# A state-space layer on 8 cores: u times B as TensorE products with diagonal matrices that DMAs lay out

## The chip, the cores and the metric

The kernel runs on the 8 cores of one Trainium2 chip. Each core has TensorE (matrix products into PSUM, recorded as PE, its loads of weights as PEld), VectorE (DVE), ScalarE (ACT), GpSimd (POOL) and SyncE (SP), which here only issues DMAs. The metric is the device time in microseconds of the slowest core.

## The reference

A layer norm of x (4 sequences of 1024 tokens, width 256), then a selective state-space layer and a small quantised linear layer on the same normalised tokens, both added to x. What is cut: the layer norm, the convolution, the linear layer, the gate.

```python
delta = softplus(einsum('bld,ed->ble', xc, Wd) + bd)
Bm = einsum('bld,nd->bln', xc, Wb)          # 16 states
Cm = einsum('bld,nd->bln', xc, Wc)
def step(h, inputs):
    dt, bt, ct, xt_ = inputs
    decay = exp(A[None] * dt[:, :, None])
    inp = dt[:, :, None] * xt_[:, :, None] * bt[:, None, :]
    h = decay * h + inp
    y = einsum('bdn,bn->bd', h, ct)
    return (h, y)
```

With u = dt * x the input of state n is u * B_n: a vector over channels times one number for each token.

## The kernel before

A core takes one half of a sequence: 512 tokens (MAIN), and for the second halves the 512 tokens ahead of them (PREFIX), from which only the state at the boundary is wanted. A tile is 128 partitions. Most data lie with channels on partitions (2 halves of 128 channels) and 512 tokens along a row. Numbers that belong to a token (B, C) can be applied as a scale only where tokens lie on partitions, so the kernel keeps a turned copy of u, `u_tok` (4 tiles of 128 tokens x 256 channels).

The time goes into a loop over 16 states n. For each:

- ScalarE computes the decays of both halves, `exponentials` (L448, 128x1024), four slots ahead at most, and after the transposes of the previous state multiplies the turned states by C, `times_c` (L456, four tiles).
- GpSimd multiplies the prefix's decays by u, `times_u_halves` (L339).
- u times B of the main tokens is made in token layout, four tiles of 128x256 a state, in a ring of `TOKS` = 3: most tiles by GpSimd (`times_b`, L345), zero, one or two by ScalarE (`times_b_last`, L466, split by `tiles_of_act`). State 0 is made otherwise, by VectorE.
- TensorE turns these tiles back to channels on partitions with eight transposes into one of two PSUM banks (`turn_ub`, L827), spreads B of the prefix over partitions (`fill_b`, four transposes, L799), turns the states into token layout (`turn_states`, eight transposes, L862), and turns the products with C back while summing them (`sum_states`, eight transposes, L872).
- VectorE forms the starting state of each half (`start_state`, L647) and runs the recurrence over 512 tokens (`scan`, L663), which reads u times B from PSUM.

The order on each engine is written out by hand, with semaphores between engines. In iteration n of TensorE's loop: wait for scan (n, 0), `turn_ub(n+1, 0)`, wait for scan (n, 1), `turn_ub(n+1, 1)`, `sum_states(n-2)`, `fill_b(n+2)`, for four values of n a tile of the linear layer (`linear`, L850), `turn_states(n)`. `fill_b(n+2)` waits for both starting states of n+1, `turn_states(n)` for the products with C of n-1. VectorE takes in turn both starting states and both scans of a state. On ScalarE, `times_c` of a state is followed by two exponentials of a later one. On GpSimd `times_b(n)` is followed by `times_u_halves(n)`. After the last state, line 532 on ScalarE, line 399 on GpSimd, lines 741 and 743 on VectorE, the output projection (L881) and the stores follow.

SP issues the loads at the start (nine DMAs, L269 to L278) and then only waits for the output tiles. Before the loop, `bc_tok` (B and C in token layout) is copied from PSUM by VectorE (L710), from the projection `project_bc`; the other small projection is `project_prefix_b`.

Of the kernel before, what the change touches and what calls it, by code (L numbers as in the profile page):

```python
# [14 lines left out]
P = 128  # L15
# [6 lines left out]
def build_program(L, D, STATE, TAPS, RANK):  # L22
# [9 lines left out]
    HIST = 3  # L32
    TOKS = 3
    RING = 2
# [7 lines left out]
    def dram(name, shape, kind="ExternalInput"):  # L42
        return nc.dram_tensor(name, shape, F32, kind=kind).ap()
# [9 lines left out]
    bias_in = dram("bias", [1, 2 * D])  # L53
    out = dram("out", [P, TT, D], "ExternalOutput")

    with ExitStack() as ctx:
# [3 lines left out]
        def sem(name):  # L60
            return ctx.enter_context(nc.semaphore(name))
# [39 lines left out]
        exps = sb("exps", [P, SLOTS, HALVES, 2, T])  # L101
        ub_tok = sb("ub_tok", [P, TOKS, TT, D])
        hist = sb("hist", [P, HIST, HALVES, T])
# [90 lines left out]
        ub_first = sem("ub_first")  # L194
        ub_pool = sem("ub_pool")
        ub_act = sem("ub_act")
        ub_turned = sem("ub_turned")
# [52 lines left out]

        def ub_tok_slot(n):
            return ub_tok[:, n % TOKS]

        def tiles_of_act(n):

            return 2 if n == 1 else 0 if n % 4 == 1 else 1


        acts_up_to = lambda n: sum(tiles_of_act(k) > 0 for k in range(1, n + 1))

# [5 lines left out]
        def _(sp):  # L266
            lower, first = slice(0, P // 2), slice(0, PAIRS)
            for j in range(PAIRS):
# [8 lines left out]
                         ).then_inc(bias_loaded, 16)  # L277
            sp.dma_start(WoT[:], wo_in).then_inc(wo_loaded, 16)  # L278
            first_tile = 0
            for n, tiles in enumerate(OUT_TILES):  # L280
# [7 lines left out]
        def _(pool):  # L288
# [12 lines left out]
            nc.gpsimd.memset(xn[:, PREFIX, :, T:T + PAD], 0.0)  # L301
            nc.gpsimd.memset(steps[:, :, PREFIX, 0:1], 0.0).then_inc(zeros_set, 1)
            pool.wait_ge(zeros_set, 1)

# [35 lines left out]

            def times_b(n):
                if n - TOKS >= 1:
                    pool.wait_ge(ub_turned, HALVES * (n - TOKS))
                for tt in range(TT - tiles_of_act(n)):
                    ins = nc.gpsimd.tensor_scalar(ub_tok_slot(n)[:, tt], u_tok[:, tt], bc_tok[:, tt, n:n + 1], 0.0,  # L345
                                                  ALU.mult, ALU.add)
                ins.then_inc(ub_pool, 1)

            for c in (PREFIX, MAIN):
# [30 lines left out]
            for h in range(HALVES):  # L380
                times_u(1, h)
            pool.wait_ge(bc_ready, 1)
            pool.wait_ge(u_tok_ready, PAIRS)
            times_b(1)
            for n in range(2, STATE):
                times_b(n)
                if n < LAST:
                    times_u_halves(n)
            for h in range(HALVES):
# [14 lines left out]
        def _(act):  # L404
# [54 lines left out]

            def times_b_last(n):  # L460
                if tiles_of_act(n) == 0:
                    return
                if n - TOKS >= 1:
                    act.wait_ge(ub_turned, HALVES * (n - TOKS))
                for tt in range(TT - tiles_of_act(n), TT):
                    ins = nc.scalar.activation(ub_tok_slot(n)[:, tt], u_tok[:, tt], ACT.Identity,  # L466
                                               scale=bc_tok[:, tt, n:n + 1])
                ins.then_inc(ub_act, 1)

            act.wait_ge(zeros_set, 1)  # L470
# [39 lines left out]
            for j in range(PAIRS):  # L510
                nc.scalar.copy(u_tok[:, 2 * j:2 * j + 2].rearrange("p t d -> p (t d)"), banks[:, 4 + j]
                               ).then_inc(u_tok_ready, 1)
            act.wait_ge(u_tok_ready, PAIRS)
            act.wait_ge(bc_ready, 1)
            times_b_last(1)
            for h in range(HALVES):
                exponentials(2, h)
            times_b_last(2)
            for h in range(HALVES):
                exponentials(3, h)  # L520
            times_b_last(3)
            act.wait_ge(bg_halved, 1)
# [4 lines left out]
            for n in range(1, STATE):  # L527

                times_c(n - 1, 0)
                if n == LAST:  # L530
                    act.wait_ge(c_last_done, 1)
                    nc.scalar.copy(c_last[:], b_ps).then_inc(c_last_ready, 1)
                times_c(n - 1, 1)
                if n + 3 < STATE:
                    for h in range(HALVES):
                        exponentials(n + 3, h)
                    times_b_last(n + 3)
                if n == 7:
                    act.wait_ge(linear_done, 1)
                    nc.scalar.copy(linear_sb[:], linear_ps).then_inc(linear_copied, 1)  # L540
# [216 lines left out]
        def _(pe):  # L757
# [62 lines left out]
            def turn_ub(n, h):  # L820
                i = HALVES * n + h
                pe.wait_ge(ub_pool, n)
                pe.wait_ge(ub_act, acts_up_to(n))

                pe.wait_ge(scanned, i - RING + 1)
                for tt in range(TT):
                    ins = nc.tensor.transpose(ub_ps(i)[:, tt * P:(tt + 1) * P],  # L827
                                              ub_tok_slot(n)[:, tt, h * P:(h + 1) * P], ident[:])
                ins.then_inc(ub_turned, 1)
# [189 lines left out]
```

## Time and profile before

| | us |
|---|---|
| median of 3 runs | 105.57 |
| lowest, highest | 105.30, 105.64 |
| the profiled execution, device time | 105.14 |
| its span on the slowest core (core 5) | 103.3 |
| spans of the eight cores | 101.9 to 103.3 |

The span is from the first to the last instruction of a core; device time adds what lies around it. The page of the profile gives the busy time of each engine, the span in 40 slices and the costliest groups of instructions; the trace also gives a timeline by engine, windows, waits and DMA issues. A timeline row gives the start and the time until the end of a group of instructions of one line; since TensorE's instructions are pipelined, the pace of a run of them is read from one start to the next, not from the lengths. The granted clock of TensorE stands in a window's row as a share of 2.4 GHz: 1.00 there is 2.4 GHz, 0.50 is 1.2 GHz.

### The profile page before, as it was taken

The page shows a single profiled execution, that of the slowest core. Times are in us where ns is not written, and L with a number is a line of the kernel's source. Part 1 is how long each engine was busy: PE and PEld are TensorE (multiplying, and loading weights), DVE is VectorE, ACT ScalarE, POOL GpSimd, SP SyncE. Part 2 cuts the span into 40 slices and gives each one's busy share as a digit, 9 for nine tenths or more (in the row PEclk, how much of TensorE's full clock was granted, in tenths as well). Part 3 has the DMA queues.
Part 4 walks back from the last instruction along what each step waited for, and adds up shares of the span by engine and source line. Part 5 has one row for each costly group of instructions (what it writes and reads, how often), then busy time and mean ns, then how long its engine had stood idle before and what let it go on. Part 6 is the DMA issues. An engine that isn't in the chain of part 4 may idle for free.

```text
span 103.3 us, 2411 instructions; the slowest of 8 cores (101.9 to 103.3 us)
## 1 busy us (share of the span) xinstructions
PE 90.7 (88%) x588; PEld 70.0 (68%) x588; DVE 87.6 (85%) x162; ACT 81.9 (79%) x145; POOL 80.3 (78%) x111
## 2 busy tenths in 40 slices
PE   3994869989999999489889999999999998999790
PEld 1341536334899448269779999889999876888560
DVE  0247787999996999999999989999999989995771
ACT  0511995749999999999999999999999999948000
POOL 3032486883799999999999999999999999962800
PEclk9999999999976999999999999999999999999999
DMA  0969700000000000000000000000000000000005
GB/s 10 193 150 327 266 29 3 0 3 3 6 0 0 0 0 0 0 0 6 3 0 0 3 6 0 0 0 0 6 3 0 0 0 3 6 0 0 0 0 203
DMA packets 1948, 3.18 MB, mean 31 GB/s; under 512 B 256, under 2 KB 640, under 8 KB 1936
## 3 DMA queue, kind: packets, MB, share of 16 engines
q1 hardware_dynamic: 1488, 2.39, 8.6%
q10 hardware_dynamic: 448, 0.65, 2.3%
q8 instruction: 5, 0.08, 0.3%
q14 instruction: 7, 0.06, 0.2%
HBM read 2.51 MB, written 0.52 MB: 29 GB/s over the span
## 4 chain that ended last, share of the span: by engine, by line
PE 42%; POOL 21%; issue 14%; DMA 7%; ACT 6%; DVE 6%; ACTq 1%; POOLq 0%; DVEq 0%
PE banks L827 10%; PE banks L862 10%; PE banks L872 9%; POOL exps L339 9%; DMA consts_sb<-consts 7%; POOL ub_tok L345 7%; PE banks L799 4%; PE banks L881 4%; PE banks L850 3%; DVE banks L602 2%; POOL u L369 2%; POOL exps L334 2%; POOL q_val L376 2%; DVE acc L583 1%; ACTq L407 1%
## 5 line engine op out<-in xcount | busy, mean ns | idle before, releaser
L663 DVE TENSOR_TENSOR_SCAN hist<-exps,h,banks 128x512 f32<-128x512 f32 (+1 forms) x32 | 38.2, 1235 | 0.5 <-PE banks L827 0.3
L448 ACT ACTIVATE exps<-steps,a_col 128x1024 f32<-128x1024 f32 x32 | 35.7, 1200 | 0.0
L339 POOL TENSOR_TENSOR exps<-exps,u 128x1024 f32<-128x1024 f32 x13 | 30.7, 2365 | 0.3 <-ACT exps L448 0.2
L456 ACT ACTIVATE hc_tok<-banks,bc_tok 128x256 f32<-128x256 f32 x60 | 24.3, 532 | 1.9 <-PE banks L862 1.8
L345 POOL TENSOR_SCALAR ub_tok<-u_tok,bc_tok 128x256 f32<-128x256 f32 x47 | 21.6, 473 | 0.0
L647 DVE SCALAR_TENSOR_TENSOR exps<-exps,banks 128x512 f32<-128x512 f32 x32 | 20.6, 679 | 1.1 <-POOL exps L339 0.8
L827 PE MATMUL banks<-consts_sb,ub_tok 128*128 128x128 f32 x120 | 17.5, 276 | 2.8 <-POOL ub_tok L345 1.3
L827 PEld LDWEIGHTS banks<-consts_sb,ub_tok 128*128 128x128 f32 x120 | 13.0, 141 | 5.7 <-issue 5.5
L862 PE MATMUL banks<-consts_sb,hist 128*128 128x128 f32 x120 | 16.3, 274 | 0.3
L872 PE MATMUL banks<-consts_sb,hc_tok 128*128 128x128 f32 x120 | 15.6, 273 | 0.3 <-ACT hc_tok L456 0.3
L862 PEld LDWEIGHTS banks<-consts_sb,hist 128*128 128x128 f32 x120 | 13.5, 141 | 1.7 <-issue 0.9
L872 PEld LDWEIGHTS banks<-consts_sb,hc_tok 128*128 128x128 f32 x120 | 13.5, 141 | 0.5 <-issue 0.5
L799 PE MATMUL banks<-consts_sb,bp_tok 128*128 128x128 f32 x64 | 10.1, 283 | 1.0 <-DVE exps L647 0.9
L889 PE MATMUL banks<-warm 128*128 128x512 bf16 x28 | 8.3, 460 | 1.7 <-POOL warm L296 1.7
L799 PEld LDWEIGHTS banks<-consts_sb,bp_tok 128*128 128x128 f32 x64 | 7.6, 142 | 2.4 <-issue 2.4
L308 POOL TENSOR_TENSOR rstd<-var_eps,minus_half 128x2 f32<-128x2 f32 x4 | 2.8, 695 | 8.1 <-DVE neg_mean L571 8.1
L778 PE MATMUL banks<-xc,WdT 128*128 128x512 f32 x16 | 7.3, 601 | 0.5 <-ACT xc L436 0.4
L334 POOL TENSOR_TENSOR exps<-exps,u 128x512 f32<-128x512 f32 x6 | 7.7, 1300 | 0.0
L562 DVE BATCH_NORM_STATS2 stats<-x_tok 128x6 f32<-128x256 f32 x8 | 3.0, 417 | 5.3 <-DMA x_tok<-x 5.3
L466 ACT ACTIVATE ub_tok<-u_tok,bc_tok 128x256 f32<-128x256 f32 x13 | 7.1, 556 | 0.1
L889 PEld LDWEIGHTS banks<-warm 128*128 128x128 bf16 x28 | 3.1, 114 | 6.0 <-issue 4.2
L778 PEld LDWEIGHTS banks<-xc,WdT 128*128 128x128 f32 x16 | 2.9, 189 | 4.9 <-issue 4.8
(105 smaller groups left out, 119.6 us busy)
## 6 DMA issues: line engine op xcount, KB each, us to landing
x_tok<-x SPq DMA_DIRECT2D x2, 128.0 KB, 3.0
x_tok<-x ACTq DMA_DIRECT2D x2, 128.0 KB, 4.8
x_tok<-x SPq DMA_DIRECT2D x1, 256.0 KB, 6.4
kern_sb<-kern SPq DMA_DIRECT2D x1, 256.0 KB, 7.7
x_tok<-x ACTq DMA_DIRECT2D x1, 256.0 KB, 8.2
WdT<-wd_t SPq DMA_DIRECT2D x1, 256.0 KB, 8.2
WgT<-wg_t SPq DMA_DIRECT2D x1, 256.0 KB, 8.6
bias_sb<-bias SPq DMA_DIRECT2D x1, 256.0 KB, 8.8
```

The source lines that it names most:

```text
L339: nc.gpsimd.tensor_tensor(eu, eu, u[:, PREFIX], ALU.mult).then_inc(eu_ready, HALVES)
L345: ins = nc.gpsimd.tensor_scalar(ub_tok_slot(n)[:, tt], u_tok[:, tt], bc_tok[:, tt, n:n + 1], 0.0, ALU.mult, ALU.add)
L448: nc.scalar.activation(slot(n)[:, h], steps[:, h], ACT.Exp, scale=a_col[:, h, n:n + 1]).then_inc(exps_ready, 1)
L456: ins = nc.scalar.activation(hc_tok[:, n % 2, tt], hT_ps[:, tt], ACT.Identity, scale=bc_tok[:, tt, STATE + n:STATE + n + 1])
L647: nc.vector.scalar_tensor_tensor(out=eu, in0=eu, scalar=1.0, in1=b_ps, op0=ALU.mult, op1=ALU.mult, accum_out=h0[:, n, h:h + 1]).then_inc(h ...
L663: nc.vector.tensor_tensor_scan(hist_slot(n)[:, h, tok], slot(n)[:, h, MAIN, tok], ub_ps(i)[:, tok], start, ALU.mult, ALU.add).then_inc(sca ...
L778: ins = nc.tensor.matmul(delta_ps(c, e), WdT[:, h, e * P:(e + 1) * P], xc[:, c, h], start=(h == 1), stop=(h == 0))
L799: ins = nc.tensor.transpose(to[:, tt * P:(tt + 1) * P], tok[:, tt, n:n + 1].broadcast_to([P, P]), ident[:])
L827: ins = nc.tensor.transpose(ub_ps(i)[:, tt * P:(tt + 1) * P], ub_tok_slot(n)[:, tt, h * P:(h + 1) * P], ident[:])
L862: ins = nc.tensor.transpose(hT_ps[:, tt, h * P:(h + 1) * P], hist_slot(n)[:, h, tt * P:(tt + 1) * P], ident[:])
L872: ins = nc.tensor.matmul(y_ps(j)[:, h, t * P:(t + 1) * P], hc_tok[:, n % 2, 2 * j + t, h * P:(h + 1) * P], ident[:], is_transpose=True, st ...
L889: nc.tensor.matmul(warm_ps, warm[:, 0:P], warm[:], start=True, stop=True)
```

## The change

The product of u_tok and B moves from GpSimd and ScalarE into TensorE. Where a tile of u times B was made in token layout and then transposed, TensorE now multiplies the tile of `u_tok` (128 tokens x 128 channels) by a 128x128 matrix that has B of state n for the 128 tokens on its diagonal; the product is u times B with channels on partitions. `turn_ub` has the same eight instructions in the program, now as products rather than transposes.

The diagonal matrices come from DMAs on SP. A DRAM tensor `images` has four slots, each for the four token tiles of a state (256 KB). All four are set to zero at the start from a cleared `b_diag` in SBUF (GpSimd clears it, SP stores it). Then for each state one DMA (`lay_out`) writes 512 single elements of `bc_tok` onto the diagonals of an image, and another loads the image into one of four slots of `b_diag`. On SP the order is `lay_out(1)`, `lay_out(2)`, and then for each n: wait for the slot's `turn_ub`, wait for image n, load n, `lay_out(n+2)` (which waits for the load of state n-2). ScalarE's exponentials of states 2 and 3 stand one behind the other ahead of its wait for `bc_tok`; GpSimd runs the products `times_u_halves` one behind the other.

```diff
-    TOKS = 3
+    DIAGS = 4
+    images = dram("images", [DIAGS, P, TT, P], "Internal")
-        ub_tok = sb("ub_tok", [P, TOKS, TT, D])
+        b_diag = sb("b_diag", [P, DIAGS, TT, P])
+        def on_diagonals(n):
+            return bass.AP(images.tensor, n % DIAGS * P * TT * P, [[TT * P + 1, P], [P, TT], [1, 1]])
@@ sync
+            sp.wait_ge(diags_zero, 1)
+            sp.dma_start(images.rearrange("s p t k -> p s (t k)"), b_diag[:].rearrange("p s t k -> p s (t k)")
+                         ).then_inc(images_zero, 16)
+            def lay_out(n):
+                if n - DIAGS >= 1:
+                    sp.wait_ge(diag_made[n % DIAGS], 16 * ((n - 1) // DIAGS))
+                sp.dma_start(on_diagonals(n), bc_tok[:, :, n:n + 1],
+                             allow_slow_non_contiguous=True).then_inc(image_made[n % DIAGS], 16)
+            sp.wait_ge(images_zero, 16)
+            sp.wait_ge(bc_ready, 1)
+            lay_out(1)
+            lay_out(2)
+            for n in range(1, STATE):
+                if n - DIAGS >= 1:
+                    sp.wait_ge(ub_turned, HALVES * (n - DIAGS))
+                sp.wait_ge(image_made[n % DIAGS], 16 * ((n - 1) // DIAGS + 1))
+                sp.dma_start(diag_slot(n), image(n)).then_inc(diag_made[n % DIAGS], 16)
+                if n + 2 < STATE:
+                    lay_out(n + 2)
@@ gpsimd
+            nc.gpsimd.memset(b_diag[:], 0.0).then_inc(diags_zero, 1)
-            times_b(1)
-            for n in range(2, STATE):
-                times_b(n)
-                if n < LAST:
-                    times_u_halves(n)
+            for n in range(2, LAST):
+                times_u_halves(n)
@@ scalar
-            times_b_last(1)
-            for h in range(HALVES):
-                exponentials(2, h)
-            times_b_last(2)
-            for h in range(HALVES):
-                exponentials(3, h)
-            times_b_last(3)
+            for n in (2, 3):
+                for h in range(HALVES):
+                    exponentials(n, h)
+            act.wait_ge(bc_ready, 1)
...
-                    times_b_last(n + 3)
@@ tensor
-                pe.wait_ge(ub_pool, n)
-                pe.wait_ge(ub_act, acts_up_to(n))
+                pe.wait_ge(diag_made[n % DIAGS], 16 * ((n - 1) // DIAGS + 1))
+                pe.wait_ge(u_tok_ready, PAIRS)
                 pe.wait_ge(scanned, i - RING + 1)
                 for tt in range(TT):
-                    ins = nc.tensor.transpose(ub_ps(i)[:, tt * P:(tt + 1) * P],
-                                              ub_tok_slot(n)[:, tt, h * P:(h + 1) * P], ident[:])
+                    ins = nc.tensor.matmul(ub_ps(i)[:, tt * P:(tt + 1) * P], u_tok[:, tt, h * P:(h + 1) * P],
+                                           diag_slot(n)[:, tt], start=True, stop=True)
                 ins.then_inc(ub_turned, 1)
```

## Rows read from the trace of the kernel before

**Rows 1.** The page, busy time by engine, with share of the span and instructions
```profile
PE 90.7 (88%) x588; PEld 70.0 (68%) x588; DVE 87.6 (85%) x162; ACT 81.9 (79%) x145; POOL 80.3 (78%) x111
```

**Rows 2.** Windows of core 5: busy us (x instructions) of each engine, granted clock, DMA
```profile
57.00:67.00 10.00, 9.94 (x88) 9.57 (x87) 9.71 (x18) 10.00 (x19) 10.00 (x11) 1.00 0.01 2
```

**Rows 3.** Waits from 44.3 to 92.6 us, one row: total, times, longest
```profile
DVE exps L647 <- POOL exps L339: 0.8, 3, 0.5
```

**Rows 4.** Timeline of VectorE: start, us, engine, line, operation, count
```profile
39.45 2.45 DVE L663 TENSOR_TENSOR_SCAN hist<-exps,h,banks 128x512 f32<-128x512 f32 x2
...
46.03 0.67 DVE L647 SCALAR_TENSOR_TENSOR exps<-exps,banks 128x512 f32<-128x512 f32 x1
...
47.22 2.45 DVE L663 TENSOR_TENSOR_SCAN hist<-exps,h,banks 128x512 f32<-128x512 f32 x2
49.59 0.67 DVE L647 SCALAR_TENSOR_TENSOR exps<-exps,banks 128x512 f32<-128x512 f32 x1
```

**Rows 5.** Timeline of ScalarE
```profile
47.08 2.21 ACT L448 ACTIVATE exps<-steps,a_col 128x1024 f32<-128x1024 f32 x2
...
50.58 2.24 ACT L448 ACTIVATE exps<-steps,a_col 128x1024 f32<-128x1024 f32 x2
```

**Rows 6.** Timeline of GpSimd
```profile
50.00 2.37 POOL L339 TENSOR_TENSOR exps<-exps,u 128x1024 f32<-128x1024 f32 x1
...
53.71 2.36 POOL L339 TENSOR_TENSOR exps<-exps,u 128x1024 f32<-128x1024 f32 x1
```

**Rows 7.** Timeline of TensorE (matmuls), a stretch with no gap
```profile
57.30 1.04 PE L827 MATMUL banks<-consts_sb,ub_tok 128*128 128x128 f32 x8
58.18 1.04 PE L872 MATMUL banks<-consts_sb,hc_tok 128*128 128x128 f32 x8
59.05 0.60 PE L799 MATMUL banks<-consts_sb,bp_tok 128*128 128x128 f32 x4
59.49 1.03 PE L850 MATMUL banks<-Wff,xn 128*128 128x256 f32 x4
60.35 1.04 PE L862 MATMUL banks<-consts_sb,hist 128*128 128x128 f32 x8
```

**Rows 8.** Timeline of TensorE: the two projections with few columns
```profile
26.38 1.87 PE L793 MATMUL banks<-consts_sb,xc 128*128 128x32 f32 x16
28.08 2.31 PE L786 MATMUL banks<-consts_sb,xc 128*128 128x16 f32 x16
```

**Rows 9.** Windows of line 786 on TensorE: busy, granted clock, DMA share, GB/s
```profile
29.50:30.00 0.50, 0.50 (x4) 0.50 0.00 0
```

**Rows 10.** Timeline of TensorE: loop start, first full state, last transposes of states
```profile
38.56 1.09 PE L827 MATMUL banks<-consts_sb,ub_tok 128*128 128x128 f32 x8
...
44.35 1.04 PE L862 MATMUL banks<-consts_sb,hist 128*128 128x128 f32 x8
...
92.58 1.04 PE L862 MATMUL banks<-consts_sb,hist 128*128 128x128 f32 x8
```

**Rows 11.** Timeline of VectorE: B and C copied
```profile
28.68 0.27 DVE L710 COPY bc_tok<-banks 128x128 f32<-128x128 f32 x1
```

**Rows 12.** The page, DMA queues: packets, MB, share of 16 engines
```profile
q1 hardware_dynamic: 1488, 2.39, 8.6%
```

**Rows 13.** The DMA view, issues: count, KB each, median us to landing
```profile
x_tok<-x SPq DMA_DIRECT2D x2, 128.0 KB, 3.0
...
WoT<-wo_t SPq DMA_DIRECT2D x1, 256.0 KB, 8.3
out<-xn_tok SPq DMA_DIRECT2D x1, 256.0 KB, 2.1
```

**Rows 14.** Timeline of GpSimd at the start
```profile
1.06 0.52 POOL L296 MEMSET warm<- 128x512 bf16 x1 [0.38 <-POOLq L23]
...
6.16 0.71 POOL L308 TENSOR_TENSOR rstd<-var_eps,minus_half 128x2 f32<-128x2 f32 x1 [4.36 <-DVE neg_mean L571]
```

**Rows 15.** Windows: DMA share and GB/s after the loads
```profile
14.00:20.00 6.00, 5.90 (x21) 3.09 (x22) 4.83 (x9) 4.70 (x10) 4.23 (x15) 1.00 0.00 1
```

More of the change, by code:

```diff
@@ L194, in build_program @@
         ub_first = sem("ub_first")
-        ub_pool = sem("ub_pool")
-        ub_act = sem("ub_act")
+        diags_zero = sem("diags_zero")
+        images_zero = sem("images_zero")
+        image_made = [sem(f"image_made{i}") for i in range(DIAGS)]
+        diag_made = [sem(f"diag_made{i}") for i in range(DIAGS)]
         ub_turned = sem("ub_turned")
@@ L249, in hist_slot, with diag_slot, image @@
             return hist[:, n % HIST]
[L251 to L259, printed above, removed]
+        def diag_slot(n):
+            return b_diag[:, n % DIAGS]
+        def on_diagonals(n):
+            return bass.AP(images.tensor, n % DIAGS * P * TT * P, [[TT * P + 1, P], [P, TT], [1, 1]])
+        def image(n):
+            return images[n % DIAGS]
         s0, s_lo, s_res, s_all, s_q, s_inv, ns_hi, ns_lo, s_neg = (sc[:, i:i + 1] for i in range(9))
@@ L339, in times_u_halves @@
                 nc.gpsimd.tensor_tensor(eu, eu, u[:, PREFIX], ALU.mult).then_inc(eu_ready, HALVES)
[L341 to L347, printed above, removed]
             for c in (PREFIX, MAIN):
@@ L381, in _ @@
                 times_u(1, h)
-            pool.wait_ge(bc_ready, 1)
-            pool.wait_ge(u_tok_ready, PAIRS)
-            times_b(1)
-            for n in range(2, STATE):
-                times_b(n)
-                if n < LAST:
-                    times_u_halves(n)
+            for n in range(2, LAST):
+                times_u_halves(n)
             for h in range(HALVES):
@@ L458, in times_c @@
                 ins.then_inc(hc_ready, 1)
[L460 to L468, printed above, removed]
             act.wait_ge(zeros_set, 1)
@@ L512, in _ @@
                                ).then_inc(u_tok_ready, 1)
-            act.wait_ge(u_tok_ready, PAIRS)
+            for n in (2, 3):
+                for h in range(HALVES):
+                    exponentials(n, h)
             act.wait_ge(bc_ready, 1)
-            times_b_last(1)
-            for h in range(HALVES):
-                exponentials(2, h)
-            times_b_last(2)
-            for h in range(HALVES):
-                exponentials(3, h)
-            times_b_last(3)
             act.wait_ge(bg_halved, 1)
```

## The prediction

> **What bounds the kernel now.** I read four views, in this order. The page's busy times [rows 1] say only that four engines lie between 78% and 88%, so the bound has to be found inside the loop over the 16 states, from 38.6 us to 93.5 us. The window 57 to 67 us [rows 2] shows TensorE, ScalarE and GpSimd busy for practically all of it and VectorE for 9.71 of 10 us, and the waits [rows 3] are tiny: everything is near its limit together. So I read what one state costs on each engine from the timelines.
>
> VectorE: from one state's first start to the next is 49.59 - 46.03 = 3.56 us [rows 4], without idle time (two starting states and two scans; two scans take 2.45). ScalarE: two exponentials and four products with C take 50.58 - 47.08 = 3.50 us in a state in which it has no tile of u times B [rows 5]; a tile adds some 0.4 (four of hc_tok take 3.50 less the exponentials' 2.1, so 0.35 each). GpSimd: one product of 2.36 and three tiles of u times B, 53.71 - 50.00 = 3.71 us [rows 6]. TensorE in a stretch without a gap [rows 7]: eight transposes from 57.30 to 58.18 (0.88), eight from 58.18 to 59.05 (0.87), four from 59.05 to 59.49 (0.44), so 0.109 us each. A plain state has 28 of them, 28 x 0.109 = 3.05 us. Four states also have a tile of the linear part, four records of 256 columns from 59.49 to 60.35, 0.86 us.
>
> From the transposes of state 1 at 44.35 to those of state 14 at 92.58 are 13 states in 48.23 us [rows 10], 3.71 each: between VectorE's 3.56 and what GpSimd with ScalarE and linear tiles need. TensorE has about half a microsecond of slack in a plain state.
>
> **What the change removes.** GpSimd loses its three or four tiles a state and needs 2.36 us, ScalarE loses its tile and needs 3.50. If nothing else changed, VectorE would set 3.56 us, and 13 states would take 46.3: a gain of 48.2 - 46.3 = 1.9 us and no more.
>
> **What it adds on TensorE.** Each of the eight transposes of ub_tok becomes a real product of a 128x128 tile of u_tok with 128 columns. Such a float32 product is recorded twice where a transpose is recorded once: the two products of a linear tile are the four records of rows 7, and the eight of each small projection are sixteen [rows 8]. No row has a run of 128-column ones, so I bound a record from two sides. By the columns streamed: 256 columns take 0.86/4 = 0.215 us, so 128 take 0.107. By the loading of weights, which the few columns of a projection can't hide: line 793 begins 16 records in 1.87 less the length of one, about 0.276 (the usual length of such a record), so 15 intervals in 1.59, 0.106 each. Line 786 took (2.31 - 0.26)/15 = 0.137, but the granted clock halved within it, to 0.50 [rows 9]; I keep that as the far end. The two near ones agree with each other and with a transpose, which also loads 128 columns of weights for 128 columns streamed, so I take 0.109 a record. Then 8 products cost 16 x 0.109 = 1.74 us in place of 0.87, and a plain state on TensorE costs 36 x 0.109 = 3.92 us, more than VectorE's 3.56. TensorE becomes the bound.
>
> One rule speaks for a larger cost. The rows show no more than a factor of two between a product and a transpose. The Trainium skill, TensorE: Matmul & The Clock Gate, section Terms, calls the transpose mode four times faster for float32. By that a product would take 4 x 0.109 = 0.44 us and a state 5.7; by the rows it is half that, and the rows stand nearer. It is rival 4 below.
>
> The sum from 44.35 on, one state to the next: 13 x 3.92 + 4 x 0.86 = 54.4 us against 48.2, **+6.2 us**. Nothing gives it back: turn_ub of a state needs the scans of the state before, which VectorE, at 1.22 us a scan and started as soon as its bank is filled, ends over 1 us before TensorE comes to them in a period of 3.92, and the last scans need ub of state 15, which TensorE delivers 0.87 + 0.87 us (a sum and the states' transposes) ahead of the end of the last transposes of states; the tail behind these is the same work as before. At 44.35 itself I expect no shift: until there VectorE is the bound (its scans of state 1 run from 39.45 [rows 4]), and TensorE's longer turn_ub of states 1 and 2 only pushes against VectorE's own pace: from 38.56, two turn_ub pairs, a fill and the transposes of state 0 are 1.74 + 0.44 + 0.87 + 1.74 = 4.8 us, to 43.4, before TensorE needs the starting state that held it until 43.9. At most 0.4 of it shows, or is given back.
>
> **What it adds on the queues.** (a) Clearing b_diag on GpSimd: 2048 elements at the rate of `warm`, 512 in 0.52 us [rows 14], is about 2.1 us. GpSimd is idle for 4.36 us until 6.16 right behind it: no cost; it would cost what exceeds 4.3. (b) The store of 1 MB of zeros, queued on SP behind WoT, which lands about 14.4 us: at four times a 256 KB store's 2.1 us it is done before 23, and the DMA engines are idle from 14 to 20 us [rows 13, 15]. The first user waits until 28.9: no cost. SP has nothing behind it but this.
> (c) Per state, 512 elements of 4 bytes into the image, then 256 KB back. SP itself waits for each, in this order: load n waits for image n, then lay_out(n+2) waits for load n-2; only the output stores are behind them. A load: between 2.1 us (store) and 8.3 (WoT in the crowd of the start), nearest to the uncrowded 3.0 of the first loads [rows 13]. A layout: at least 2 us, as any small transfer; above that, 32 elements on each of the 16 DMA engines. One packet of the large queue took 0.086 x 16 x 103.3 / 1488 = 0.095 us [rows 12]; 32 of them are 3.1 us. I take 5 us, bounds 2 and, at three times a packet's price, 11. Two layouts are in flight, so SP's period is (layout + about 1 of issuing and waiting)/2 = 3 us, under TensorE's 3.92. It falls behind TensorE only if a layout takes over about 7 us (28.95 + 0.5 + L + 3 for the first diagonal and seven times L + 1 for the fifteenth are then past 96).
> The first diagonal: bc_tok is ready at 28.95 [rows 11], + 0.5 + 5 + 3 = 37.4, before TensorE's 38.56 [rows 10]. Its cover is 1.1 us; a slower layout shows one for one up to the 7 us, though TensorE's 0.4 and the later gaps take some of it.
>
> What an element costs there has a page too: the Trainium skill, DMA: Bandwidth & Descriptors, sections Specifications and Rules for kernel authors, says that a non-contiguous last dimension becomes one descriptor per element, and that transfers under 512 bytes make the engine read, modify and write. No row here shows either; it is the direction of rival 2.
>
> **The rivals.**
> 1. Forecast, TensorE is the bound at 3.9 us a state: the profiled 105.14 + 6.2 = 111.3 us, less some 0.2 of slack early and plus 0.1 or so of median over profiled execution (105.57 against 105.14, but within their scatter): 111.2. Its own range is 109.5 to 113. Chance 0.62.
> 2. The diagonals come late: layouts over 7 us. At 8 us SP's period is 4.5: diagonal 15 comes seven pairs of 9 us after diagonal 1 (28.95 + 0.5 + 8 + 3 = 40.4), at 103.4, where TensorE would want it at about 96 (the end of the last transposes, 99.3, less twice 1.74); that is 119 us. At 7.5 it is 115, at 10 about 135. For it: nothing in the trace is an element-wise transfer, and the two waits are in series. Against: 7 us would be 0.16 us an element beyond the fixed 2. Chance 0.20, half of it under 118.
> 3. A record costs 0.137 (line 786's pace): 28 x 0.109 less 8 x 0.109 plus 16 x 0.137 = 4.37 a state, 13 x 4.37 + 3.4 - 48.2 = +12.0: 117 us. Against it is line 793. Chance 0.07.
> 4. A product costs four transposes: 2.18 + 8 x 0.44 = 5.7 a state, 13 x 5.7 + 3.4 - 48.2 = +29: 134 us. Chance 0.03.
> 5. Faster: products hide one of their two records behind the other's weights, so that TensorE stays under VectorE's 3.56. It decides at 20 x 0.109 + 16r = 3.56, r = 0.086 us a record. Then the gain of the relieved GpSimd stays, 105.14 - 1.9 = 103.2 us. Against it: no row has a record of 128 columns or of 128 loaded weights under 0.106. Chance 0.06; with r between 0.086 and 0.096 it would be near no change, chance 0.02.
>
> **How the numbers follow.** The time is that of case 1, 111.2 us. The range 108.0 to 118.0 holds case 1, case 3 and half of case 2. Faster by over 0.3% (about what a measurement of this kernel tells from no change): 0.06. Within it: 0.02. Slower: 0.92.
>
> **What would show it.** Right: TensorE's line of turn_ub with 240 records at 0.109 start to start, no idle time of TensorE from 45 to 99 us, VectorE idle some 0.3 us a state and released by turn_ub's matmuls, GpSimd idle for a third of the loop. If TensorE waits for a DMA of b_diag, it is case 2: the landing time of `images<-bc_tok` is the number to read. If TensorE's eight products take more than 1.9 us from first to last start, cases 3 or 4. If VectorE is never released by TensorE, case 5.

## The result and the profile after

The changed kernel takes 114.48 us (median of 4, 113.02 to 123.69) against 105.60 (4 runs of before): a ratio of 1.076, interval 1.064 to 1.088. Ratios are taken over undisturbed runs alone, here two of the four: the others have one die at a lower clock, or lie more than 1.5% above the fastest run of their kernel, as the profiled execution of 114.97 us does, and where no ratio is given below there were too few undisturbed runs. Timed once more beside the experiments it takes 112.34 us, ratio 1.063 (1.052 to 1.073). It is slower, as forecast, and both times lie in the range of 108 to 118; the forecast value of 111.2 is 1.1 and 3.3 us too low. Only the second time lies in the 109.5 to 113 that the prediction gave its own case; the first lies above it, in the part of the range that was there for late diagonals and for dearer records, and neither of these came.

The page after, for its slowest core; its first two fences answer to [rows 1] and, with the landing times, to [rows 13].

```profile
PE 104.3 (92%) x708; PEld 85.6 (76%) x708; DVE 87.7 (77%) x162; ACT 77.9 (69%) x132; POOL 60.9 (54%) x65
...
PEclk9999656999976999999999999999999999999999
...
L662 DVE TENSOR_TENSOR_SCAN hist<-exps,h,banks 128x512 f32<-128x512 f32 (+1 forms) x32 | 38.3, 1234 | 7.7 <-PE banks L826 7.3
L367 POOL TENSOR_TENSOR exps<-exps,u 128x1024 f32<-128x1024 f32 x13 | 30.7, 2365 | 24.4 <-ACT exps L463 24.4
...
L471 ACT ACTIVATE hc_tok<-banks,bc_tok 128x256 f32<-128x256 f32 x60 | 23.7, 477 | 13.3 <-PE banks L861 13.3
L826 PE MATMUL banks<-b_diag,u_tok 128*128 128x128 f32 x240 | 29.8, 276 | 0.1
L826 PEld LDWEIGHTS banks<-b_diag,u_tok 128*128 128x128 f32 x240 | 28.1, 192 | 0.8 <-issue 0.8
```

TensorE is at 92%, GpSimd has fallen from 78% to 54%. The groups show who now waits for whom: the scans on VectorE waited 7.3 us for the products (L826), `times_c` on ScalarE 13.3 us for the turned states (L861), GpSimd 24.4 us for ScalarE. VectorE's share of this, some 0.5 us a state, and GpSimd's, over two fifths of the loop, are above the 0.3 us and the third that were forecast. TensorE itself was idle for only 0.1 us before the products. There are 240 records of line 826 where there were 120.

DMA issues of the changed kernel: KB each and the median from issue to landing.

```profile
b_diag<-images SPq DMA_DIRECT2D x15, 256.0 KB, 3.8
images<-b_diag SPq DMA_DIRECT2D x1, 1024.0 KB, 11.1
...
WoT<-wo_t SPq DMA_DIRECT2D x1, 256.0 KB, 9.4
...
images<-bc_tok SPq DMA_DIRECT2D x15, 2.0 KB, 4.0
```

A layout lands 4.0 us after its issue and a load 3.8; nothing on TensorE waits for either. The timeline of TensorE in a stretch that answers to [rows 7]:

```profile
47.54 1.04 PE L861 MATMUL banks<-consts_sb,hist 128*128 128x128 f32 x8
48.59 2.30 PE L826 MATMUL banks<-b_diag,u_tok 128*128 128x128 f32 x16
...
52.91 1.95 PE L826 MATMUL banks<-b_diag,u_tok 128*128 128x128 f32 x16
54.70 1.04 PE L871 MATMUL banks<-consts_sb,hc_tok 128*128 128x128 f32 x8
55.57 0.60 PE L798 MATMUL banks<-consts_sb,bp_tok 128*128 128x128 f32 x4
56.01 1.04 PE L861 MATMUL banks<-consts_sb,hist 128*128 128x128 f32 x8
56.88 1.95 PE L826 MATMUL banks<-b_diag,u_tok 128*128 128x128 f32 x16
```

Sixteen records from 52.91 to 54.70 are 1.79 us, 0.112 each, and the period is 56.88 - 52.91 = 3.97 us. There is no gap from 48.6 us to the last transposes of states:

```profile
102.71 1.04 PE L861 MATMUL banks<-consts_sb,hist 128*128 128x128 f32 x8
```

From the transposes of state 1 to these is 102.71 - 47.54 = 55.17 us, where [rows 10] had 48.23. Taken apart, the 10.1 us between the two spans (113.4 and 103.3; the device times differ by 9.8) are +6.9 in these 13 states, +3.2 ahead of them (47.54 against 44.35), and nothing behind (10.7 us from the last transposes to the end of the span in both).

The windows of this core (busy us and instructions of PE, PEld, DVE, ACT and POOL, then the granted clock, DMA share, GB/s) show where its late start is from:

```profile
11.00:20.00 9.00, 8.29 (x29) 4.68 (x29) 5.98 (x18) 5.50 (x15) 4.53 (x11) 0.62 0.45 175
34.00:39.00 5.00, 5.00 (x19) 3.45 (x18) 4.45 (x7) 5.00 (x7) 4.96 (x4) 0.81 0.58 65
62.00:72.00 10.00, 10.00 (x89) 9.85 (x89) 7.60 (x13) 8.48 (x17) 5.05 (x3) 1.00 0.22 55
```

In two stretches ahead of the loop the granted clock is 0.62 and 0.81 on average, that is at 1.2 GHz for part of them. Three of the four cores with a clock of 1.00 throughout began state 1 at 42.40 to 42.87 us. The clock is not all of it: the fourth, core 7, began at 43.89, and its layer norm began on the last tiles of x at 12.28 us, 1.3 later than on core 0, which is all that it is behind core 0 at the loop. On core 1 these tiles came later still. The same instructions on core 1, then on core 0:

```profile
12.76 0.75 DVE L561 BATCH_NORM_STATS2 stats<-x_tok 128x6 f32<-128x256 f32 x2 [0.40 <-DMA x_tok<-x]
```
```profile
10.94 0.75 DVE L561 BATCH_NORM_STATS2 stats<-x_tok 128x6 f32<-128x256 f32 x2 [0.46 <-DMA x_tok<-x]
```

So 1.8 of the 5.0 us between these two cores were there by then, and the rest came in the stretches at the lower clock and behind them. Late starts are the part that the sum did not have, and they come back below.

### The profile page after: what moved, and what is told of

It reads as the page before. It is cut to its first block, busy times and chain, and to the rows that moved or that the text cites. A ratio compares the mean times of both kernels' runs of the same rounds, so it can differ in the third digit from the quotient of the medians.

```text
span 113.4 us, 2639 instructions; the slowest of 8 cores (108.3 to 113.4 us)
## 1 busy us (share of the span) xinstructions
PE 104.3 (92%) x708; PEld 85.6 (76%) x708; DVE 87.7 (77%) x162; ACT 77.9 (69%) x132; POOL 60.9 (54%) x65
## 2 busy tenths in 40 slices
DMA packets 12558, 8.22 MB, mean 72 GB/s; under 512 B 8432, under 2 KB 8816, under 8 KB 12544
## 4 chain that ended last, share of the span: by engine, by line
PE 75%; DMA 7%; issue 5%; DVE 4%; ACT 3%; ACTq 1%; POOL 1%; DVEq 0%; POOLq 0%
PE banks L826 23%; PE banks L861 10%; PE banks L871 10%; PE banks L798 7%; DMA consts_sb<-consts 7%; PE banks L770 3%; PE banks L880 3%; PE banks L777 3%; PE banks L849 3%; PE banks L832 3%; PE banks L758 2%; PE banks L785 2%; PE banks L792 2%; PE banks L814 1%; ACTq L422 1%
## 5 line engine op out<-in xcount | busy, mean ns | idle before, releaser
L367 POOL TENSOR_TENSOR exps<-exps,u 128x1024 f32<-128x1024 f32 x13 | 30.7, 2365 | 24.4 <-ACT exps L463 24.4
L463 ACT ACTIVATE exps<-steps,a_col 128x1024 f32<-128x1024 f32 x32 | 35.0, 1158 | 0.0
L471 ACT ACTIVATE hc_tok<-banks,bc_tok 128x256 f32<-128x256 f32 x60 | 23.7, 477 | 13.3 <-PE banks L861 13.3
L826 PE MATMUL banks<-b_diag,u_tok 128*128 128x128 f32 x240 | 29.8, 276 | 0.1
L826 PEld LDWEIGHTS banks<-b_diag,u_tok 128*128 128x128 f32 x240 | 28.1, 192 | 0.8 <-issue 0.8
L861 PE MATMUL banks<-consts_sb,hist 128*128 128x128 f32 x120 | 15.6, 273 | 0.0
L861 PEld LDWEIGHTS banks<-consts_sb,hist 128*128 128x128 f32 x120 | 13.7, 141 | 0.4
L798 PE MATMUL banks<-consts_sb,bp_tok 128*128 128x128 f32 x64 | 10.1, 283 | 0.4 <-DVE exps L646 0.4
L770 PE MATMUL banks<-xn,taps 128*128 128x512 f32 x8 | 5.8, 843 | 0.6 <-ACT xn L441 0.6
L414 POOL TENSOR_TENSOR hc_last<-hist,c_last 128x256 f32<-128x256 f32 x4 | 2.8, 727 | 6.6 <-ACT c_last L532 6.6
## 6 DMA issues: line engine op xcount, KB each, us to landing
images<-b_diag SPq DMA_DIRECT2D x1, 1024.0 KB, 11.1
```

The source lines that it names most:

```text
L367: nc.gpsimd.tensor_tensor(eu, eu, u[:, PREFIX], ALU.mult).then_inc(eu_ready, HALVES)
L463: nc.scalar.activation(slot(n)[:, h], steps[:, h], ACT.Exp, scale=a_col[:, h, n:n + 1]).then_inc(exps_ready, 1)
L471: ins = nc.scalar.activation(hc_tok[:, n % 2, tt], hT_ps[:, tt], ACT.Identity, scale=bc_tok[:, tt, STATE + n:STATE + n + 1])
L770: ins = nc.tensor.matmul(conv_ps, taps[:, k], conv_tokens(PREFIX, 0, k), start=(k == 0), stop=(k == PAD))
L798: ins = nc.tensor.transpose(to[:, tt * P:(tt + 1) * P], tok[:, tt, n:n + 1].broadcast_to([P, P]), ident[:])
L826: ins = nc.tensor.matmul(ub_ps(i)[:, tt * P:(tt + 1) * P], u_tok[:, tt, h * P:(h + 1) * P], diag_slot(n)[:, tt], start=True, stop=True)
```

## The experiments

Each was run against the kernel before on the same chip. Theory A is that of the forecast: TensorE, with 16 records in the place of 8, bounds the loop. Theory B: the DMAs of the diagonals, by their latency or traffic, hold the loop back. A third question is where the surplus over the sum comes from.

**The changed kernel again.** No edit.

> The changed kernel once more, beside the others. Theory A (TensorE's products bound the loop) and theory B (the DMAs of the diagonals, or their traffic, hold it back) both expect what was measured, 1.07 to 1.08 of before, 113 to 114.5 us; the steady state of TensorE is 3.97 us a state.

As both theories expected: ratio 1.063 (1.052 to 1.073), 112.34 us. All eight cores have 55.16 or 55.17 us between the transposes of state 1 and those of state 14.

**Only four diagonals laid out and loaded.**

```diff
-            for n in range(1, STATE):
-                if n - DIAGS >= 1:
-                    sp.wait_ge(ub_turned, HALVES * (n - DIAGS))
+            for n in range(1, DIAGS + 1):
...
-                if n + 2 < STATE:
+                if n + 2 <= DIAGS:
                     lay_out(n + 2)
```

> SP lays out and loads only the diagonals of states 1 to 4; the later states use those four again, so the output lacks their own B. From about 48 us on no DMA runs. Theory A: no change, within 0.7 us of the changed kernel, 3.97 us a state on TensorE. Theory B: without the traffic the loop comes back to before's pace, 106 to 108 us.

113.13 us, ratio 1.068 (1.057 to 1.079). The loop is again 55.17 us on every core, although from slice 16 on the page's two rows of 40 slices show hardly any traffic, 0 to 6 GB/s, until the stores:

```profile
DMA  0989930000109750000000000000000000000005
GB/s 31 165 181 351 398 145 3 3 3 6 1 2 155 69 150 0 6 0 3 0 6 0 0 3 0 6 0 0 0 3 6 0 0 0 0 6 0 3 0 187
```

Theory B is out for the loop: its traffic costs nothing.

**The products alone, in the kernel before.**

```diff
-                    ins = nc.tensor.transpose(ub_ps(i)[:, tt * P:(tt + 1) * P],
-                                              ub_tok_slot(n)[:, tt, h * P:(h + 1) * P], ident[:])
+                    ins = nc.tensor.matmul(ub_ps(i)[:, tt * P:(tt + 1) * P],
+                                           ub_tok_slot(n)[:, tt, h * P:(h + 1) * P], ident[:],
+                                           start=True, stop=True)
```

> The kernel before with one edit: turn_ub multiplies the tiles of ub_tok by the identity as a real float32 product, where it transposed them; no diagonals, no new DMAs, GpSimd and ScalarE still make u times B. Theory A: TensorE needs 3.97 us a state, so 13 states and four linear tiles take 55.2 us in place of 48.2: 112.5 us, up to 114 where GpSimd's 3.7 to 4.2 us comes on top. Theory B: 105.6 to 107.

111.92 us, ratio 1.060 (1.050 to 1.069), and 55.16 to 55.17 us of loop on all cores. One edit, without diagonals, DMAs or relief of another engine, gives the whole loss. GpSimd's tiles do not come on top, which the expectation allowed for: at 3.97 us a state TensorE is slower than they are.

**The change without the products.**

```diff
-                    ins = nc.tensor.matmul(ub_ps(i)[:, tt * P:(tt + 1) * P], u_tok[:, tt, h * P:(h + 1) * P],
-                                           diag_slot(n)[:, tt], start=True, stop=True)
+                    ins = nc.tensor.transpose(ub_ps(i)[:, tt * P:(tt + 1) * P],
+                                              u_tok[:, tt, h * P:(h + 1) * P], ident[:])
```

> The changed kernel with transposes of u_tok in the place of the products; all layouts and loads still run and are still waited for, but B is left out of u times B for states 1 to 15. Theory A: TensorE falls to 3.05 us a state, VectorE bounds at 3.56: 1.9 us less than before in the loop, 103.7 us, plus up to 1.5 us if the start is later than before's. Theory B: stays at 110 or more.

Median 104.26 us, where the kernel before took 105.85 beside it; the profiled execution 104.57, no ratio. The loop is 46.93 to 46.95 us on all cores, with all DMAs running. VectorE sets it; starting states and scans of two states of this kernel:

```profile
69.46 0.68 DVE L646 SCALAR_TENSOR_TENSOR exps<-exps,banks 128x512 f32<-128x512 f32 x1
...
70.07 2.45 DVE L662 TENSOR_TENSOR_SCAN hist<-exps,h,banks 128x512 f32<-128x512 f32 x2
72.43 0.66 DVE L646 SCALAR_TENSOR_TENSOR exps<-exps,banks 128x512 f32<-128x512 f32 x1
...
73.02 0.69 DVE L646 SCALAR_TENSOR_TENSOR exps<-exps,banks 128x512 f32<-128x512 f32 x1
...
73.64 2.45 DVE L662 TENSOR_TENSOR_SCAN hist<-exps,h,banks 128x512 f32<-128x512 f32 x2
76.01 0.66 DVE L646 SCALAR_TENSOR_TENSOR exps<-exps,banks 128x512 f32<-128x512 f32 x1
```

76.01 - 72.43 = 3.58 us a state. So in the loop the relief of GpSimd and ScalarE is worth 48.23 - 46.94 = 1.3 us on the core of the rows, of the 1.9 that the sum gave as the most. On the cores of the kernel before that start early the loop takes up to 49.45 us, and there the relief is worth 2.5, more than that most.

**Half of the products.** The kernel before, with products by the identity for the first channel half and transposes for the second.

```diff
+                    to, tile = ub_ps(i)[:, tt * P:(tt + 1) * P], ub_tok_slot(n)[:, tt, h * P:(h + 1) * P]
+                    ins = (nc.tensor.matmul(to, tile, ident[:], start=True, stop=True) if h == 0
+                           else nc.tensor.transpose(to, tile, ident[:]))
```

> The kernel before with real products by the identity for the first channel half of u times B and transposes for the second. TensorE needs 24 x 0.109 + 8 x 0.112 = 3.51 us in a plain state, just under VectorE's 3.56 and before's own 3.71. Theory A with a threshold: 13 x 3.51 + 3.44 = 49.1 us against 48.2, so 0.5 to 2 us over before, 106 to 107.8. Rival, that each product costs its own surplus wherever it stands: half of the full kernel's 6 us, 109.

Ratio 1.0075 (1.0027 to 1.012); the loop is 49.31 to 49.37 us on all cores, where TensorE's own sum was 49.1. That is also what the early cores of the kernel before take (49.4). Half of the products cost 0.75%, all of them 6%: the price has a threshold, TensorE's distance to the others' pace.

**Half of the columns.** As the products alone, but each streams 64 columns.

```diff
-                    ins = nc.tensor.matmul(ub_ps(i)[:, tt * P:(tt + 1) * P],
-                                           ub_tok_slot(n)[:, tt, h * P:(h + 1) * P], ident[:],
+                    ins = nc.tensor.matmul(ub_ps(i)[:, tt * P:tt * P + P // 2],
+                                           ub_tok_slot(n)[:, tt, h * P:(h + 1) * P], ident[:, 0:P // 2],
                                            start=True, stop=True)
```

> The kernel before with real products by the identity, as in e3_products_alone, but each streams only 64 of the 128 columns; the other 64 tokens of every 128 are left out of u times B. The question is what the 0.112 us of a record are made of. If the 128 columns streamed set it, a record falls towards 0.06 us, 16 of them to about 1 us, TensorE needs 3.2 us a state and the time is before's, 105.5 to 106.5. If the loading of 128 weight columns sets it (0.106 in the small projections), 16 records still take 1.7 to 1.8 us and the time stays at 111.3 to 112.3.

The profiled execution takes 111.98 us, and the timeline of TensorE shows why:

```profile
50.24 1.90 PE L827 MATMUL banks<-consts_sb,ub_tok 128*128 128x64 f32 x16
51.97 1.04 PE L873 MATMUL banks<-consts_sb,hc_tok 128*128 128x128 f32 x8
52.85 0.60 PE L799 MATMUL banks<-consts_sb,bp_tok 128*128 128x128 f32 x4
53.29 1.04 PE L863 MATMUL banks<-consts_sb,hist 128*128 128x128 f32 x8
54.16 1.90 PE L827 MATMUL banks<-consts_sb,ub_tok 128*128 128x64 f32 x16
```

Sixteen records take 51.97 - 50.24 = 1.73 us, 0.108 each, against 0.112 with twice the columns; the loop is 54.55 us on seven cores. Streaming is not what a record costs here. What is left does not depend on the columns streamed: the loading of the 128 weight columns, as the expectation has it, or another cost that every record has. In all of these records the weights have 128 columns, so the runs do not tell the two apart.

**One layout in flight.**

```diff
-            lay_out(1)
-            lay_out(2)
+            lay_out(1)
...
-                if n + 2 < STATE:
-                    lay_out(n + 2)
+                if n + 1 < STATE:
+                    lay_out(n + 1)
```

> The changed kernel with one layout in flight instead of two: SP lays out n+1 (not n+2) behind the load of n. A layout lands 4.0 us after its issue and SP needs about 0.6 more a state, so SP's period is 4.6 to 4.9 us, above TensorE's 3.97 with its linear tiles (4.2 on average). Theory A, by which the diagonals arrive in time in the changed kernel but would not at such a period: diagonal 15 arrives about 73 us after bc_tok is ready where TensorE wants it at 68.6, so 4 to 5 us more than the changed kernel, 116 to 118 us, with TensorE waiting for the loads of b_diag. Rival: four slots of look-ahead absorb it and the time is that of the changed kernel, 112 to 114.

Ratio 1.069 (1.061 to 1.078, from two runs), profiled 112.6 us, loop 55.17 us: no effect. The expectation of 4 to 5 us more took the first profile's 4.0 us for a layout. Here a layout, with a load beside it, lands in 3.4 us and a load in 2.9, and SP issued its loads 3.9 us apart on average (31.10 to 85.15 for fifteen), below TensorE's 55.17/13 = 4.24, so the diagonals still kept up.

**Nothing in flight at once.** In addition SP waits for the load of n before it lays out n+1.

```diff
+                    sp.wait_ge(diag_made[n % DIAGS], 16 * ((n - 1) // DIAGS + 1))
+                    lay_out(n + 1)
```

> The changed kernel with nothing in flight at once on SP: it lays out n+1 only when the load of n has landed. With 3.0 to 3.4 us from issue to landing of a layout and 2.9 of a load, as when one layout was in flight, the period is about 6.4 us a state. Theory A with DMAs as the bound: diagonal 15 comes 96 us after bc_tok is ready where TensorE wants it at 68.6, so about 27 us more than the changed kernel, 139 us, and TensorE's waits name the DMA of b_diag. If the look-ahead of four slots hides it, 112 to 114.

127.5 us (126.97 and 128.06). Now TensorE does wait for the DMAs. First the row of its waits (us in total, times, longest), then the landing times:

```profile
PE banks L826 <- DMA b_diag<-images: 12.9, 10, 2.0
```
```profile
b_diag<-images SPq DMA_DIRECT2D x15, 256.0 KB, 2.7
...
images<-bc_tok SPq DMA_DIRECT2D x15, 2.0 KB, 2.4
```

The mechanism is as expected; the size is 13 to 15 us over the changed kernel in place of 27, since a layout with nothing beside it lands in 2.4 us and a load in 2.7; SP issued its loads 5.7 us apart on average (29.58 to 109.01 for fifteen), where 6.4 was expected. A layout beside others landed in 3.4 us (one layout in flight) and in 3.4 to 4.0 in the two profiles of the changed kernel.

**The zeros stored later.**

```diff
             sp.wait_ge(diags_zero, 1)
+            sp.wait_ge(copied_act, 1)
```

> The changed kernel, with SP storing the megabyte of zeros only after the first turned tile has been copied (about 13 us), when all loads have landed. If that store slows the last loads (x, the constants) on some cores and so the start, the slowest core gains 0.5 to 2 us: 111 to 112. If it costs nothing there, as forecast, the time is that of the changed kernel.

The profiled execution takes 112.3 us, within the changed kernel's own, and its cores still begin state 1 between 42.5 and 44.9 us (the changed kernel, timed again: 41.9 to 45.4). The store lands in 4.4 us rather than 11, but nobody was waiting. No ratio is given, so this shows only that there is no gain of the expected size.

**Two mixtures.** Products with diagonals for a few states, and tiles of u times B as before for the others, in the kernel before. First for states 1, 5, 9 and 13 (one tile of ScalarE for states 3, 7, 11 and 15), then for states 3, 7 and 12 (ScalarE's share as before).

```diff
+    DIAG_STATES = (1, 5, 9, 13)      # second version: (3, 7, 12)
...
+                    to, chans = ub_ps(i)[:, tt * P:(tt + 1) * P], slice(h * P, (h + 1) * P)
+                    ins = (nc.tensor.matmul(to, u_tok[:, tt, chans], b_diag[:, DIAG_STATES.index(n), tt],
+                                            start=True, stop=True) if n in DIAG_STATES
+                           else nc.tensor.transpose(to, ub_tok_slot(n)[:, tt, chans], ident[:]))
```

> A mixture: states 1, 5, 9 and 13 by products with diagonals (all four laid out and loaded once), the other eleven as before, by tiles of GpSimd (ScalarE makes one tile for states 3, 7, 11 and 15 only), zeros stored late. Averages a state: TensorE (3 x 3.05 + 3.97)/4 + 0.26 = 3.54, GpSimd (4 x 2.36 + 11 x 0.47)/4 = 3.65, ScalarE 3.50 + 0.1 = 3.6, VectorE 3.56. Theory A: the loop falls from 3.71 to some 3.6 to 3.65 a state, 0.8 to 1.4 us under before, 104.2 to 105. If the order inside a state matters more than the averages, no gain or a loss up to 1 us.

> Products with diagonals for states 3, 7 and 12 alone, chosen so that none falls into an iteration of TensorE with a linear tile, and none so early that its diagonal is waited for; the other states as before, ScalarE's share included. Totals over the 13 states: TensorE 13 x 3.05 + 3.44 + 3 x 0.92 = 45.9 us, VectorE 46.3, GpSimd 13 x 2.36 + about 34 x 0.47 = 46.7, against before's 48.2. Theory A: 0.5 to 1.5 us under before, 104.4 to 105.4. If the loop's linear iterations (3.92 on TensorE) and not GpSimd set before's 3.71, no gain.

Neither gains: ratios 1.029 (1.021 to 1.037, from two runs) and 1.024 (1.012 to 1.036, from three), profiled 108.44 and 107.19 us, so both lose more than was expected at the worst. In the first, four layouts run side by side and land in 6.8 us; the first diagonal is late, and TensorE waits for it:

```profile
39.69 3.49 PE L857 MATMUL banks<-b_diag,u_tok 128*128 128x128 f32 x16 [1.88 <-DMA b_diag<-images]
...
47.03 1.04 PE L893 MATMUL banks<-consts_sb,hist 128*128 128x128 f32 x8
```

The window of the sixteen records, right behind this wait, has a granted clock of 0.54, and they take 3.3 us:

```profile
39.70:43.00 3.30, 3.30 (x17) 3.30 (x18) 1.28 (x1) 0.47 (x1) 3.30 (x5) 0.54 0.41 141
```

So this core begins state 1 at 47.03 us, 2.7 later than [rows 10], and that is the whole difference of the two spans (106.0 against 103.3).

The loops take 48.1 and 48.6 us (one core of the second 49.1). That is below the 49.4 of the early cores before, but above what the averages gave (46.8 to 47.5 for the first, 46.7 for the second). An iteration with a linear tile needs 3.92 us on TensorE and one with products 3.97, both above VectorE's 3.56. Seven such iterations of thirteen in the second mixture would cost up to 7 x 0.4 us, which the other six cannot give back, as VectorE runs no faster than 3.56. That this is all of it was only argued.

Most of what the second mixture loses in its profile lies behind the loop. From the last transposes of states to the end of the span it takes 12.3 to 12.9 us on its eight cores, where the kernel before takes 10.7 to 11.1, and the last stores land late; the kernel before, then the second mixture:

```profile
out<-xn_tok SPq DMA_DIRECT2D x2, 128.0 KB, 1.9
```
```profile
out<-xn_tok SPq DMA_DIRECT2D x2, 128.0 KB, 2.9
```

Its slowest core ends 2.3 us later than that of the kernel before, 0.4 of it ahead of the loop, 0.3 in it and 1.6 behind. The edit touches nothing there and the first mixture does not show it (10.7 to 10.9 us), so its cause stays open, and the ratio says little of the loop.

## Why the prediction came out as it did

**What bounds the kernel before.** Right as far as it went: everything close together, 3.71 us a state on core 5. What it missed is that 48.23 us is one core's number. The other cores' loops, read in the same way, take up to 49.45, and there is a pattern: the timelines of TensorE on cores 5 and 0 of the kernel before:

```profile
43.90 0.62 PE L799 MATMUL banks<-consts_sb,bp_tok 128*128 128x128 f32 x4 [0.91 <-DVE exps L647]
...
93.46 0.60 PE L799 MATMUL banks<-consts_sb,bc_tok 128*128 128x128 f32 x4
```
```profile
41.88 0.62 PE L799 MATMUL banks<-consts_sb,bp_tok 128*128 128x128 f32 x4 [0.91 <-DVE exps L647]
...
92.60 0.60 PE L799 MATMUL banks<-consts_sb,bc_tok 128*128 128x128 f32 x4
```

On core 5 the transposes of `fill_b` ahead of state 1's transposes come 43.90 - 41.88 = 2.0 us later than on core 0, but after the last ones only 93.46 - 92.60 = 0.9 later: the loop before takes up part of a late start. The same two cores on GpSimd, its product for state 2:

```profile
38.43 2.38 POOL L339 TENSOR_TENSOR exps<-exps,u 128x1024 f32<-128x1024 f32 x1
```
```profile
37.64 2.37 POOL L339 TENSOR_TENSOR exps<-exps,u 128x1024 f32<-128x1024 f32 x1
```

These are 0.8 us apart, as the ends are, and GpSimd is busy almost without a break from there on. That points to GpSimd's chain as what sets the end, with TensorE catching up to it where it starts late; no run here took that apart. It fits that in the change without the products, where GpSimd has that work no more and VectorE sets the loop, nothing is caught up: its cores begin state 1 between 41.62 and 45.37 us and are as far apart at state 14 (88.56 to 92.31).

**What the change removes.** A gain of "1.9 us and no more" holds for core 5, where 1.3 is measured when the products are left out. It does not hold for the early cores, with 2.5.

**What it adds on TensorE.** Right in kind and nearly in size. A record is 0.112 us, where the sum took 0.109 from its two near bounds of 0.106 and 0.107; that is 13 x 16 x 0.003 = 0.6 us, and 55.17 against 54.4 is 0.8. Against the 49.4 us of the early cores the loop grew by 5.8 us and not by 6.9, so that the 6.2 lies between the two. The assumption behind 0.109, that loading 128 weight columns and streaming 128 columns cost alike, hid that the columns streamed hardly count: with half of them a record still takes 0.108. The rule of the Trainium skill that was weighed there (TensorE: Matmul & The Clock Gate, section Terms: transpose mode four times faster for float32) would have made the time 134 us by the forecast's working; by these runs a product of this size costs 0.224 against 0.109, a factor of 2.05, so rival 4 is out. The no-shift at 44.35 (at most 0.4 us was allowed) holds nearly for the cores that neither the clock nor the loads held up: 42.54 against 42.34 on core 0, 42.87 against 42.20 on core 2, 42.40 against 41.73 on core 4.

**The step that failed** is the one from one core's sum to the slowest core's time: "Nothing gives it back ... At 44.35 itself I expect no shift". TensorE now has no slack, so the 13 states take 55.17 us on every core and whatever a core starts late it ends late. In the changed kernel the cores begin state 1 between 42.40 and 47.54 us and reach state 14 between 97.57 and 102.71: 5.1 us apart in both places. In the kernel before 2.6 us apart became 1.4. The sum is good for a start as in [rows 10]: 105.14 + 6.94 = 112.1 us, where the second timing gave 112.34; the first timing has a core that began 3.2 us later. That late start goes with late tiles of x, as shown above, and with TensorE's clock, which was at 1.2 GHz for some us ahead of the loop on the late cores. Both are found in kernels without any new DMA: with half of the products the cores begin state 1 between 42.06 and 46.19 us, with the products alone the layer norm of one core begins on the last tiles of x at 12.02, and the granted clock by slices on the slowest core of the kernel with half of the columns falls in slices 11 to 13.

```profile
PEclk9999999999656999999999999999999999999999
```

Whether the change makes late starts more frequent stays open: two such stretches on one core, as in the first profile's slowest, were seen once, and the tiles of x came no later in the five other profiles with the store of zeros at the start: the layer norm begins on the last ones at 10.75 to 11.05 us, as the mean of the cores, against 10.94 in the kernel before and 11.42 in that first profile.

**The queues.** Right. The layout was put at 5 us and lands in 4.0, the load at 3.0 and lands in 3.8. The page shows that each element went as a packet of its own, or nearly: of packets under 512 B there are 8432 where the kernel before has 256, and fifteen layouts have 7680 elements.

```profile
DMA packets 12558, 8.22 MB, mean 72 GB/s; under 512 B 8432, under 2 KB 8816, under 8 KB 12544
```

SP's period was forecast as 3 us; its timeline has five loads in 45.74 - 34.68 = 11.1 us, 2.8 apart, until it waits for slots.

```profile
34.68 0.33 SPq L303 DMA_DIRECT2D b_diag<-images  x1
...
45.74 0.33 SPq L303 DMA_DIRECT2D b_diag<-images  x1
```

The cleared b_diag took 1.80 us on GpSimd where 2.1 was forecast, beneath its idle time. The store of zeros took 11.1 us behind the crowd of loads, landing at about 18, and delayed nothing that could be shown.

**The rivals.** Late diagonals (2): the experiment with nothing in flight at once shows that the mechanism is real and costs 13 to 15 us at a period of 5.7; the kernel as changed is far from it. A record of 0.137 (3), a factor of four (4), and a hidden second record (5) are excluded by the 0.112.

## What to carry to other kernels

A transpose on TensorE that is turned into a real float32 product of the same shape costs about twice, with 64 or with 128 columns streamed: up to 128 columns, count records rather than columns. Before work is moved to an engine, compare its cost an iteration with that engine's distance to the pace of the bound; up to there it is free (half of the products: 0.75%), beyond it every iteration pays. And when one engine comes to set the pace of the whole loop (TensorE here, VectorE where the products were left out), the slack that hid different starts of the cores can go, and the slowest core's time then shows them in full.

## What the runs showed of the hardware

- With 64 columns streamed instead of 128, a record of a float32 product went from 0.112 to 0.108 us only.
- A DMA of 512 single elements of 4 bytes from SBUF into DRAM landed 2.4 us after its issue alone, 3.4 to 4.0 beside loads of 256 KB, 5.6 with three of them side by side and 6.8 with four. Issuing one occupied SP for 0.36 to 0.46 us in the profile of the changed kernel, a load of 256 KB in the same loop for 0.33.
- The 13 states took 55.16 or 55.17 us on all cores in the profiles of five kernels with full products (the changed one, four diagonals, products alone, one layout in flight, zeros later), whatever the traffic beside them: a loop bound by TensorE alone repeats to 0.02%.
